# The second layer norm's rows written by ScalarE instead of VectorE

**Profiler page.** One profiled execution on the slowest core, in us unless ns is written; L12 is line 12 of the kernel. 1 busy time (PEld: TensorE's weight loads), 2 busy tenths in 40 slices (PEclk: granted clock), 3 DMA queues, 4 the chain that ended last, 5 costly groups with the idle time before them and its releaser, 6 DMA issues. The chain is left out here.

```text
span 1791.5 us, 26043 instructions
## 1 busy us (share of the span) xinstructions
PE 1752.7 (98%) x8771; PEld 1147.3 (64%) x8771; DVE 1038.2 (58%) x1514; ACT 776.7 (43%) x853; POOL 982.9 (55%) x386
## 2 busy tenths in 40 slices
PE   8999999999999999999999999999879999999999
PEld 6788888875555455554555554554357888888887
DVE  5434444458777777777777777777964352222222
ACT  4222222205555655556555555556613333333331
POOL 3110000106888988889888898888935144444441
PEclk9999999999999999999999999999999999999999
DMA  8475555563333333342333423322023042222220
GB/s 271 155 255 189 191 190 189 188 204 92 92 86 88 81 91 93 83 97 70 91 96 80 103 64 94 97 72 77 24 87 107 25 133 97 94 94 94 94 70 24
DMA packets 106579, 197.89 MB, mean 110 GB/s; under 512 B 9424, under 2 KB 42192, under 8 KB 98720
## 3 DMA queue, kind: packets, MB, share of 16 engines
q1 hardware_dynamic: 55184, 143.53, 27.9%
q10 hardware_dynamic: 50976, 52.43, 8.5%
q0 software_dynamic: 368, 1.25, 0.2%
HBM read 139.76 MB, written 57.41 MB: 110 GB/s over the span
## 5 line engine op out<-in xcount | busy, mean ns | idle before, releaser
L799 POOL TENSOR_TENSOR pool_sum<-pool_sum,prob 128x1024 f32<-128x1024 f32 x304 | 729.4, 2399 | 59.3 <-ACT prob L832 32.6
L989 DVE TENSOR_REDUCE mx<-psum 128x1 f32<-128x512 f32 x968 | 606.3, 684 | 187.2 <-PE psum L888 185.4
L832 ACT ACTIVATE prob<-psum 128x1024 f32<-128x1024 f32 x512 | 505.3, 1024 | 345.1 <-PE psum L917 332.3
L888 PE MATMUL psum<-ks,qmax 96*128 96x512 f32 x968 | 372.4, 430 | 0.3
L900 PE MATMUL psum<-prob,vh 128*32 128x512 f32 x2048 | 335.7, 599 | 0.3 <-ACT prob L832 0.3
L917 PE MATMUL psum<-qexp,ks 98*128 98x512 f32 x1024 | 325.2, 400 | 8.3 <-ACT prob L832 8.3
L900 PE MATMUL psum<-prob,ones 128*32 128x512 f32 x704 | 332.9, 599 | 0.0
L1176 POOL TENSOR_TENSOR bl<-raw,bh 128x2048 fp32r<-128x2048 f32 x38 | 175.3, 4619 | 264.7 <-ACT bh L1172 264.7
L888 PEld LDWEIGHTS psum<-ks,qmax 96*128 96x128 f32 x968 | 181.4, 187 | 204.6 <-issue 120.9
L917 PEld LDWEIGHTS psum<-qexp,ks 98*128 98x128 f32 x1024 | 185.4, 189 | 52.5 <-ACT prob L832 19.0
L900 PEld LDWEIGHTS psum<-prob,vh 128*32 128x32 f32 x2048 | 75.9, 109 | 176.4 <-issue 123.3
(11 more groups left out here) (161 smaller groups left out, 2099.2 us busy)
## 6 DMA issues: line engine op xcount, KB each, us to landing
ks<-kh_scratch SPq DMA_DIRECT2D x120, 256.0 KB, 4.0
kh_scratch<-khi ACTq DMA_DIRECT2D x16, 1024.0 KB, 4.3
kl_scratch<-klo ACTq DMA_DIRECT2D x16, 1024.0 KB, 6.3
v_scratch<-vsb ACTq DMA_DIRECT2D x16, 1024.0 KB, 5.1
vh<-v_scratch SPq DMA_DIRECT2D x16, 1024.0 KB, 4.9
raw<-w1T_dram SPq DMA_DIRECT2D x16, 1024.0 KB, 5.1
raw<-w2T_dram SPq DMA_DIRECT2D x16, 1024.0 KB, 5.1
craw<-ctxT_dram SPq DMA_DIRECT2D x15, 1024.0 KB, 5.5
```

Of the source, the lines that this page charges most:

```text
L799: eng.tensor_tensor(pool_sum[u][:, :, :], so_far, pair, ALU.add).then_inc(pool_added, 1)
L832: eng.activation(prob[:, at:at + 2, :], psum[:, 2 * b:2 * b + 2, :], ACT.Exp)\
L888: ins = eng.matmul(psum[:, bank, :], qmax[n][0:3 * E, qt * P:(qt + 1) * P], ks[n][0:3 * E, kc * CH:(kc + 1) * CH], start=True, stop=True)
L989: ins = eng.tensor_reduce(mx[:, qt, kc:kc + 1], psum[:, RING[at[2]], :], AX.X, ALU.max)
```

**Starting point.**

| what | value |
|---|---|
| time, median of three runs | 1793.12 us |
| time of the profiled execution | 1793.35 us |
| its span in the profile | 1791.5 us |
| TensorE busy | 1752.7 us (98% of the span) |
| VectorE busy | 1038.2 us (58%) |
| ScalarE busy | 776.7 us (43%) |
| GpSimd busy | 982.9 us (55%) |
| start of the block that is changed | 1320.92 us |
| first product with weights in that block | 1342.58 us |

**Computes.**

```python
x = x + xattn(layernorm(x), ctx, ctx, ...)     # 16 heads over 8192 context rows
x = x + attn(layernorm(x), W_qkva, gamma)      # the layer norm that is changed
x = x + ffn(layernorm(x), gate_w, w1, w2, shared_gu, shared_down)

def layernorm(x, eps=1e-5):
    m = mean(x, -1); v = var(x, -1)
    return (x - m) / sqrt(v + eps)

def attn(x, W_qkva, gamma):
    xn = x / max(norm(x), 1e-12) * sqrt(512) * gamma
    q, kv, a = split(xn @ W_qkva.T, 3)         # each 512 x 512
    a = sigmoid(a)
    y[t] = a[t] * y[t - 1] + kv[t]             # scan along the rows
    return q * y
```

**Modification.** VectorE computes one small operation, `shift = -mean * lr`, in place of the four rows. ScalarE writes each row as `X * lr + shift`, with both per partition, between its weight splits 0 and 1. The semaphore that TensorE's transposes wait for is unchanged.

```diff
+            shift = sb3("shift", [P, TT])
...
+            dve_shift = sem("dve_shift")
...
                 hi(0)
+                eng.wait_ge(dve_shift, 1)
+                for t in range(TT):
+                    eng.activation(XN[:, t, :], X[:, t, :], ACT.Identity, scale=lr[:, t:t + 1], bias=shift[:, t:t + 1])\
+                       .then_inc(dve_xn, 1)
                 hi(1)
...
                 link(eng, eng.tensor_tensor(lr[:, :], lr[:, :], rs[:, :], ALU.mult))
-                for t in range(TT):
-                    eng.tensor_scalar(XN[:, t, :], X[:, t, :], mv[:, t, 0:1], lr[:, t:t + 1],
-                                      ALU.subtract, ALU.mult).then_inc(dve_xn, 1)
+                eng.scalar_tensor_tensor(out=shift[:, :], in0=mv[:, :, 0], scalar=-1.0, in1=lr[:, :], op0=ALU.mult,
+                                         op1=ALU.mult).then_inc(dve_shift, 1)
```

**Effect.** About level: a run takes 0.4% less time than it did.

The kernel after takes 1787.01 us against 1794.41 us, medians of 22 runs each. The ratio is 0.996, with a 95% interval of 0.995 to 0.9971, so the change saves about 7 us (5 to 9 us).

The account below looks back on a forecast made before the run. The prediction took TensorE to wait for VectorE's four rows, held up by GpSimd's splits. A gain of 5.9 us up to the first product plus a quarter of 2.6 us for the clock led to 1786.6 us, range 1783.5 to 1789.6.

Parts of the forecast that it names:

- VectorE's rows waited for GpSimd's weight splits: Second layer norm: four rows take 10.31 us, near 0.55 us each undisturbed, because GpSimd's two splits take 9.18 us.
- ScalarE as the place: After ScalarE's first weight split, four rows at 0.605 us each end at 1333.22 us, its second split at 1335.07 us.
- The sum up to the first product: From the rows to TensorE's first weight product: it starts at 1336.69 instead of 1342.58 us, a gain of 5.9 us.
- AL beside the second split: VectorE's AL, now beside GpSimd's second split, is not slowed; a like operation with PSUM kept its 0.75 us.
- The clock: First weight products: a shorter gap may spare some 13 slow ones, up to 2.6 us more, a quarter counted.
- The feared collision: Third layer norm's rows on VectorE fall under two GpSimd splits, costing near 9 us: 1796 us; chance of slower 0.04.

**Why the prediction was right.**

The kernel took 1787.01 us instead of 1794.41 us because the four normalised rows XN, at which TensorE's transposes wait, no longer wait on VectorE for GpSimd's weight splits: they take 2.83 us of the chain of waits instead of 10.31 us. The first weight product starts 5.61 us earlier, and the 144 products behind it take 1.15 us less.

**The main cause: VectorE's rows waited for GpSimd's weight splits.** The forecast read the 10.31 us of the four rows as 2 us of work and the rest as waiting, because GpSimd's two splits of 4.6 us ran under them. That was right, and is shown by two kernels that leave the rows on VectorE. With GpSimd's first split made to wait for the rows, the four rows took 1.93 us and the first weight product started 5.93 us earlier. With one split left under the rows, they took 6.10 us. TensorE's transposes of the kernel before show which rows waited (timeline: start us, us, what, idle before and its releaser):

```profile
1330.70 1.11 PE L287 MATMUL psum<-ident,XN 128*128 128x128 f32 x8 [1.29 <-DVE XN L1389]
1335.81 1.11 PE L287 MATMUL psum<-ident,XN 128*128 128x128 f32 x4 [4.00 <-DVE XN L1389]
1340.45 1.11 PE L287 MATMUL psum<-ident,XN 128*128 128x128 f32 x4 [3.53 <-DVE XN L1389]
```

Two rows are there at once, the third at 1335.81 us, just behind the first split, and the fourth at 1340.45 us, just behind the second one, which ended at 1340.11 us (1330.93 + 9.18). The Trainium skill, SBUF — State Buffer, section "Who interferes with whom", says that VectorE and GpSimd share a pair of ports, that a `tensor_scalar` can be of the kind that needs it, and that whichever comes second "**fully blocks** (not throttle)". The traces agree: 4.7 us for a row that came second, 0.54 us for one that came first (before; min, median and max ns of one):

```profile
L1389 DVE TENSOR_SCALAR XN<-X,mv,lr x4: 540/2633/4743, 1330.1 to 1335.7; 128x512 f32<-128x512 f32 x4
```

**ScalarE as the place.** The forecast put ScalarE's rows beside the split without a delay, and so it was: 2.83 us for four. Its price for one was too low, 0.605 us, taken from ScalarE's pieces of AH (the high part of the transposed rows), which have one operand per partition where the rows have two. Measured were 0.71 us, 0.4 us more for the four. The AH pieces also read PSUM where the rows read SBUF, and no run here separates the two differences. The view of the rows on ScalarE gives min, median and max ns of one:

```profile
L1225 ACT ACTIVATE XN<-X,shift,lr x4: 798/798/801, 1330.6 to 1332.7; 128x512 f32<-128x512 f32 x4
```

The Trainium skill, ScalarE: Activation LUTs, section "What ACT_TABLE_LOAD costs", gives 186 ns + 0.833 ns an element, 93 ns more for each operand per partition, and 93 ns of overlap back to back. By that page an estimate is 799 ns for one row and 706 ns from row to row, and the trace agrees with both.

**The sum up to the first product.** The forecast was 5.9 us earlier; counted from the start of the block it was 5.61 us. The 0.4 us of the rows are partly offset by a link from AH to AL that took 0.60 us of the chain instead of 0.72 us. With the clock's part the forecast saved 6.5 us in all, and the profiles 6.76 us: that the sum came so close is in part luck, since here it took 0.3 us too much and for the clock 0.5 us too little. It also started from 1793.12 us, the median of three runs of the kernel before, where 22 runs gave 1794.41 us; by these medians the saving is 7.4 us.

**AL beside the second split.** The forecast moved AL, the low part of the transposed rows that VectorE writes, under GpSimd's second split and held that it would not wait, since it reads PSUM. It took 2.73 us for four pieces, the same as before with no split beside it. That is the step on which most of the gain hung: an AL that waited for the split's end at 1339.94 us would have put the first product past 1340 us instead of at 1336.81 us.

**The clock.** The forecast counted a quarter of 2.6 us for a shorter gap, 0.65 us, a weight that nothing in its trace fixed; measured were 1.15 us. In the kernel before 13 products began 0.43 us apart, in the kernel after 8. The granted clock shows it (stretches: us, busy us of PE, PEld, DVE, ACT and POOL, granted clock, DMA share, GB/s), before:

```profile
1331.00:1343.00 12.00, 3.45 (x17) 2.41 (x16) 10.71 (x5) 3.69 (x5) 9.11 (x2) 0.66 0.39 123
1343.00:1349.00 6.00, 6.00 (x16) 4.66 (x16) 5.05 (x4) 4.41 (x6) 3.74 (x1) 0.54 0.26 103
```

and after:

```profile
1331.00:1343.00 12.00, 8.81 (x36) 6.62 (x37) 3.28 (x5) 9.23 (x12) 9.53 (x3) 0.86 0.40 130
1343.00:1349.00 6.00, 6.00 (x28) 4.80 (x27) 4.04 (x1) 2.48 (x5) 3.95 (x1) 1.00 0.36 110
```

A granted clock of 0.5 is the level of 1.2 GHz, 1.00 that of 2.4 GHz. In stretches of 1 us it is 0.50 from 1335 to 1348 us before, beginning in the idle gap, and 0.50 from 1338 to 1341 us after. That the clock sets this spacing, and not the pace of AL, shows in AL's end: its last piece was ready at 1344.41 us before and at 1338.64 us after, and the slow products went on for 3.9 and 2.5 us. In a kernel after with 11 idle products (results unused) in front of the weight products, the low level fell under the transposes, no weight product was slow, and the 144 took 33.73 us; that the idle products moved it is not shown. That the shorter wait is what shortened the low stretch fits the other kernels, but is argued: with a split beside the rows the 144 products took 36.65 and 36.63 us, with none that held them up 35.49 to 35.54 us, one profile each.

**The feared collision did not come.** The strongest way to lose, the third layer norm's rows under a split, would have cost some 9 us. In the kernel after the split nearest to them ran from 1374.40 to 1379.03 us, and the rows began at 1380.84 us and took 1.92 us, as before.

**The order on ScalarE.** With the rows behind ScalarE's second split instead of in front of it, the first product came 0.81 us later and 5.96 of the 6.76 us were kept, so in this stretch the place is a minor part of the gain. That kernel took 1790.79 us, more than the 0.8 us explain. Of the rest of its profile's difference, 1.53 us came behind the products, where the granted clock was lower, and 2.57 us ahead of the block, about 1.6 us of them at a stretch of lower clock near 360 us. The mean granted clock of all its eight timed runs, 0.992 or 0.993, is under that of all 22 runs with the rows in front (0.994 to 0.996), so the loss recurs; whether the order causes it stays open.

**What to carry to other kernels.**

When a short elementwise operation of VectorE on SBUF lasts nearly as long as GpSimd's operation beside it, price it at its undisturbed duration, and take the rest as waiting. Such a wait can go away by moving the operation to ScalarE, or by starting GpSimd's operation after it. Here the second way, one line, did as much in the stretch (the first weight product after 15.69 us against 16.01 us), even though that product then waited for GpSimd's result; its timed gain was smaller, 5.2 us against 7.4 us, with intervals that overlap. When work moves to another engine, take its price from an operation of that engine with the same number of operands per partition and the same memory to read from.

**What the runs showed that was not expected.**

An operation far smaller than a row waited as long: VectorE's subtraction of the gate weights, 64 elements a partition with both inputs in SBUF, began beside a split in both kernels and ended with it (before, then after; min, median and max ns):

```profile
L1397 DVE TENSOR_TENSOR gl<-graw,gh x1: 4546/4546/4546, 1345.4 to 1345.4; 128x64 fp32r<-128x64 f32 x1
```

```profile
L1402 DVE TENSOR_TENSOR gl<-graw,gh x1: 4595/4595/4595, 1342.4 to 1342.4; 128x64 fp32r<-128x64 f32 x1
```

It is not on the chain here.

Code that no edit touches took two different times. Three of the six profiled runs entered the block at 1323.4 to 1324.0 us, the others at 1320.5 to 1321.0 us. In all three late ones the granted clock was 0.83 between 360 and 370 us. First the kernel before, then the kernel in which GpSimd's first split waits for the rows (stretch of 10 us, busy us of PE, PEld, DVE, ACT and POOL, granted clock, DMA share, GB/s):

```profile
360.00:370.00 10.00, 10.00 (x45) 8.16 (x44) 5.25 (x9) 0.00 (x0) 0.00 (x0) 1.00 1.01 300
```

```profile
360.00:370.00 10.00, 9.59 (x35) 7.74 (x36) 5.02 (x9) 0.00 (x0) 0.91 (x1) 0.83 1.02 278
```

The low clock is only part of it. VectorE's operation on the context rows that starts at 351.56 us in the kernel after started 0.7 to 1.4 us later in the late runs, before that stretch; the one at 362.63 us, behind it, started 2.3 to 3.0 us later. So about 1.6 us came with the low clock. The 2.6 to 3.2 us in all are more than a third of what the change gains, so single profiles are compared here from the start of the block, not by their spans. That the spread of the timed runs (1790.7 to 1796.3 us for 20 of the 22 runs of the kernel before) comes from the same place is not shown.
